# Split message terms written in their own order, and one block of columns built by ScalarE in the third layer

### Which function is being tuned?

```python
edge_index = jnp.stack([src, dst])
h = jnp.maximum(_layernorm(x, axis=-1), 0.0)
x = x + _L0_gnn_ref(h, edge_index, ...)   # sheaf messages: MLP of both ends, two reflections, scattered to src and dst
...
x = x + _L1_gnn_ref(h, src, dst, edge_weight)
# msg = w * xi * xj / (5 + 0.9 * xi + 0.1 * xj), summed by src
...
x = x + _L2_gnn_ref(h, edge_index, ...)   # GCN: sum of h[row] * norm by dst, then an MLP of the nodes
...
x = x + _L3_gnn_ref(h, edge_attr_16, ..., edge_index)
# weights of an edge from its attributes (16 -> 128 -> 256), message = h[src] @ weights, summed by dst
```

### What does the change do?

The terms of the messages are computed by operations whose innermost dimension runs over the tiles. They write the 16-bit terms in their own order and read the float32 messages with a stride, where before they read in the order of the messages and wrote with a stride. In the third layer ScalarE makes the fourth block of columns, as `relu(1 - |digit - value|)` in two passes through a scratch buffer, and VectorE makes three. The load of the low digits waits for the first pick instead of for VectorE's columns.

```diff
 # ScalarE, first layer: the first term
-                    last = nc.scalar.activation(part_h[:, 0, d].rearrange("p c t -> p t c"), m[:, :, d, :], ACT.Copy)
+                    last = nc.scalar.activation(part_h[:, 0, d], m[:, :, d, :].rearrange("p t c -> p c t"), ACT.Copy)
 # VectorE, first layer: the second term
-                    v.tensor_tensor(part_h[:, 1, 0].rearrange("p c t -> p t c"), m[:, :, 0, :],
-                                    part_h[:, 0, 0].rearrange("p c t -> p t c"), ALU.subtract).then_inc(s_split0, 1)
+                    v.tensor_tensor(part_h[:, 1, 0], m[:, :, 0, :].rearrange("p t c -> p c t"), part_h[:, 0, 0],
+                                    ALU.subtract).then_inc(s_split0, 1)
 # VectorE, second layer: split3
-                parts = [part_b[:, q].rearrange("p c t -> p t c") for q in range(3)]
-                c.link(v.tensor_copy(parts[0], msg), lambda: meanwhile(5))
-                c.link(v.tensor_tensor(mt[:, :, 0, :], msg, parts[0], ALU.subtract), lambda: meanwhile(6))
-                c.link(v.tensor_copy(parts[1], mt[:, :, 0, :]), lambda: meanwhile(7))
-                c.link(v.tensor_tensor(parts[2], mt[:, :, 0, :], parts[1], ALU.subtract), lambda: meanwhile(8))
+                parts = [part_b[:, q] for q in range(3)]
+                across = msg.rearrange("p t c -> p c t")
+                rest = mt[:, :, 0, :].rearrange("p c t -> p c t")
+                c.link(v.tensor_copy(parts[0], across), lambda: meanwhile(5))
+                c.link(v.tensor_tensor(rest, across, parts[0], ALU.subtract), lambda: meanwhile(6))
+                c.link(v.tensor_copy(parts[1], rest), lambda: meanwhile(7))
+                c.link(v.tensor_tensor(parts[2], rest, parts[1], ALU.subtract), lambda: meanwhile(8))
 # SyncE, third layer: load_low2
-                        sp.wait_ge(s_oht[2], 2 * i + s - 1)
+                        sp.wait_ge(s_picked[2], (2 * i + s) * UN[2] + 1)
 # ScalarE, third layer
+                away = packed16[0:NP, 0:PT[2] * EP]
+                def column2(i, s, chunk):
+                    act.wait_ge(s_lob[2][s], (i + 1) * 16)
+                    act.wait_ge(s_picked[2], (chunk + 1) * UN[2])
+                    act.wait_ge(s_column, chunk + 1)
+                    nc.scalar.activation(away, digits_of(2, s)[0:NP, 0, :], ACT.Abs, bias=row_lo[:, B - 1:B],
+                                         scale=-1.0).then_inc(s_away, 1)
+                    act.wait_ge(s_away, chunk + 1)
+                    nc.scalar.activation(oht[2][:, s, B - 1, :], away, ACT.Relu, bias=ones[0:NP, 0:1],
+                                         scale=-1.0).then_inc(s_column, 1)
+                def rows2_of(i, s):   # the two row copies of before, unchanged
...
-                with act.Fori(0, PAIRS) as i:
-                    for s in range(2):
...
+                column2(0, 0, 0)
+                with act.Fori(0, PAIRS - 1) as i:
+                    column2(i, 1, 2 * i + 1)
+                    rows2_of(i, 0)
+                    column2(i + 1, 0, 2 * i + 2)
+                    rows2_of(i, 1)
+                column2(PAIRS - 1, 1, CHUNKS - 1)
+                for s in range(2):
+                    rows2_of(PAIRS - 1, s)
 # VectorE, third layer: chunk2
-                        columns(2, i_next, 1 - s, chunk + 1, (2, 3))
+                        columns(2, i_next, 1 - s, chunk + 1, (2,))
 # TensorE, pick
+                if n == 2 and u == 0:
+                    pe.wait_ge(s_column, chunk + 2)
```

More of the change, by code:

```diff
@@ L317, in gnn_program @@
         s_ohs = sem("s_ohs")
+        s_away = sem("s_away")
+        s_column = sem("s_column")
         s_turned = sem("s_turned")
@@ new lines, in rows2_of @@
+                def rows2_of(i, s):
+                    act.wait_ge(s_gat[2][s], (i + 1) * ((CT - PT[2]) * 16))
+                    nc.scalar.activation(wide[:, bass.ds(i * (2 * CT) + s * CT, CT - PT[2]), :],
+                                         gat[:, s, 0:CT - PT[2], 0:C], ACT.Copy).then_inc(s_gfree[2], 1)
+                    act.wait_ge(s_folded[2], (2 * i + s + 1) * UN[2] + RING[2])
+                    nc.scalar.activation(wide[:, bass.ds(i * (2 * CT) + (s * CT + CT - PT[2]), PT[2]), :],
+                                         p_folded[s][0:EP, 0:PT[2] * C].rearrange("p (t c) -> p t c", c=C),
+                                         ACT.Copy, scale=1.0 / SCALE16).then_inc(s_put_in[2], 1)
@@ L959, in sorted_order @@
                 act.sem_inc(s_gfree[2], 2)
                 act.sem_inc(s_put_in[2], 2)
-                with act.Fori(0, PAIRS) as i:
-                    for s in range(2):
[L963 to L970, removed]
+                act.sem_inc(s_column, 1)
@@ L1471, in columns @@
                                                ALU.is_equal)
-                    if blocks[-1] == B - 1:
+                    if blocks[-1] == (B - 2 if n == 2 else B - 1):
                         last.then_inc(s_oht[n], 1)
@@ L1758, in scan2 @@
                     scan_block(Chain(dve, s_chain[2], o * 2).link, o)
-                columns(2, 0, 0, 0, range(B))
+                columns(2, 0, 0, 0, range(B - 1))
                 with dve.Fori(0, LAG) as i:
```

### What does the profiler show before the change?

How to read it: one execution, slowest core, us unless ns; L and a number is a source line. 1 busy time by engine, 2 the same in 40 slices (tenths; PEclk the granted TensorE clock), 3 DMA queues, 4 the chain that set the end, 5 groups by cost and what they waited for, 6 DMA issues and landing times. The chain is left out here.

```text
span 3446.2 us, 55150 instructions
## 1 busy us (share of the span) xinstructions
PE 2705.8 (79%) x15942; PEld 2134.5 (62%) x15942; DVE 2779.3 (81%) x5714; ACT 1208.5 (35%) x2268; POOL 2284.3 (66%) x2358
## 2 busy tenths in 40 slices
PE   5519989898999804999999996888847888879892
PEld 5507777676777604888888884444415666656661
DVE  8757989888797829999999996888825898888883
ACT  0005656565564403666666662000001211212220
POOL 0277777777676267777777773655534777777774
PEclk8557999999998957999999998999956999999896
DMA  3031111111111022222111112333301221211211
GB/s 115 9 109 17 19 32 18 31 18 33 15 18 30 18 53 75 25 24 26 25 24 26 24 21 57 110 111 109 95 18 35 38 49 36 55 46 41 49 36 24
DMA packets 154215, 147.75 MB, mean 43 GB/s; under 512 B 62464, under 2 KB 136198, under 8 KB 150973
## 3 DMA queue, kind: packets, MB, share of 16 engines
q1 hardware_dynamic: 85628, 123.39, 12.4%
q0 software_dynamic: 68544, 23.89, 6.7%
HBM read 117.10 MB, written 30.02 MB: 43 GB/s over the span
## 5 line engine op out<-in xcount | busy, mean ns | idle before, releaser
L658 POOL DMA_INDIRECT gat<-table,istage x1800 | 1873.1, 1041 | 585.4 <-issue 493.7
L1919 PE MATMUL p_ends<-onehot,stat_m 128*112 128x448 bf16 x4000 | 975.2, 398 | 43.7 <-DVEq L1719 32.9
L1919 PEld LDWEIGHTS p_ends<-onehot,stat_m 128*112 128x112 bf16 (+1 forms) x4000 | 889.9, 305 | 109.4 <-issue 82.8
L1119 DVE TENSOR_SCALAR onehot<-iota_lo,lstage 128x448 bf16<-128x448 f16 x1000 | 360.3, 373 | 95.3 <-PE p_ends L1919 95.2
L658 POOL DMA_INDIRECT gat<-table2f,istage x200 | 208.3, 1042 | 149.1 <-ACT wide L964 95.0
L853 ACT ACTIVATE hid<-p_pair,b1c 128x512 f32<-128x512 f32 x200 | 126.5, 684 | 497.1 <-PE p_pair L2249 497.1
L2115 PE MATMUL p_pair<-stat_m,tabs 112*112 112x512 f16 x800 | 196.7, 390 | 62.8 <-DVE stat_m L1470 62.8
L1999 PEld LDWEIGHTS p_pair<-w,hid 128*128 128x128 f32 x1600 | 209.8, 205 | 50.5 <-issue 48.8
L788 ACT ACTIVATE ea<-iota_lo,lstage 128x448 f16<-128x448 f16 x200 | 122.1, 658 | 331.9 <-PE p_ends L1919 266.1
L1470 DVE TENSOR_SCALAR stat_m<-onehot,row_lo 112x1536 f16<-112x1536 f16 (+1 forms) x400 | 185.9, 516 | 44.3 <-DVE wide L1827 25.7
L1999 PE MATMUL p_pair<-w,hid 128*128 128x32 f32 x1600 | 216.3, 287 | 0.0
(11 more groups left out here) (330 smaller groups left out, 5361.5 us busy)
## 6 DMA issues: line engine op xcount, KB each, us to landing
onehot<-digits_t SPq DMA_DIRECT2D x100, 336.0 KB, 4.0
gat<-table,istage POOLq DMA_INDIRECT x1800, 2.4
running<-wide SPq DMA_DIRECT2D x15, 1280.0 KB, 4.7
stat_m<-starts SPq DMA_DIRECT2D x10, 1600.0 KB, 6.4
onehot<-digits_t SPq DMA_DIRECT2D x50, 224.0 KB
stat_m<-digits_t SPq DMA_DIRECT2D x50, 178.5 KB
starts<-wide SPq DMA_DIRECT2D x1, 8000.0 KB, 23.5
packed<-digits_t SPq DMA_DIRECT2D x25, 280.0 KB, 4.3
```

Of the source, the lines that this page charges most:

```text
L658: pool.indirect_dma_start(row(s, t, d), None, table, bass.IndirectOffsetOnAxis(istage[:, s, d, t:t + 1], 0)).then_inc(landed[s], 16)
L1119: row = v.tensor_scalar(onehot_row(4, g, 0, k), iota_lo[0:EP, :], lstage[:, s, 0, t:t + 1], None, ALU.is_equal)
L1919: last = te.matmul(acc, masks[:, s, q, :, g * og + k], onehot_row(ring, g, d, k), start=False, stop=False, skip_group_check=True)
```

### How long did it take before?

| | |
|---|---|
| device time, median of 3 | 3448.83 us |
| the profiled execution | 3448.05 us |
| its span | 3446.2 us |
| TensorE busy | 2705.8 us, 79% |
| VectorE (DVE) busy | 2779.3 us, 81% |
| ScalarE (ACT) busy | 1208.5 us, 35% |
| GpSimd (POOL) busy | 2284.3 us, 66% |
| L788, ACT, 448 float16 elements from `iota_lo` | 658 ns each, x200 |
| L766, ACT, 512 float32 elements | 597 ns each, x50 |
| L774, ACT, 256 elements to `part_h` | 1319 ns each, x50 |
| the three smaller splitting operations of the second layer, L1144, L1145, L1146 | 708, 625, 732 ns each, x50 |
| L658, POOL, indirect gathers from `table` | 1041 ns each, x1800; idle before them 585.4 us, 493.7 of it "issue" |

### What was predicted before the run?

Bounds: ScalarE's unpacking delaying GpSimd in layer one, GpSimd's gathers in layer two, a VectorE-TensorE ring in layer three. 15 + 5 + 25 = 45 us, with small ends from 3449 to 3402 us; 8 in 10 between 3373 and 3430 us.

### What happened to the run time?

Run time went down by 1.4%.

The changed kernel takes 3402.64 us (median of four runs, 3390.13 to 3408.54); the kernel before takes 3448.45 us beside it (3445.82 to 3449.40). The ratio is 0.9864, with a 95% interval of 0.9832 to 0.9896: 47 us or 1.4% faster, with 11 us of uncertainty either way. The changed kernel's runs lie further apart than those of before, 18 us against 4 us.

What follows compares the result with a forecast made beforehand.

Steps and rivals of the forecast that it cites:

- small ends: Whole kernel: unspecified small gains, added to the 45 us sum to reach about 3402 us from 3449 us.
- Strided float32 is as cheap as contiguous: First two layers, VectorE: assumed condition under which it loses 0.83 us per chunk in the first, estimated 1.8 in the second.
- little lies on the path: First two layers: little of VectorE's saved work shortens the time; first layer counted 15 us, from GpSimd's 31.8 us of waits.
- GpSimd keeps its pace: Second layer: GpSimd issues gathers without a break, so it stays at 15 us per chunk despite VectorE's saved work.
- the tail: Second layer's end: 5 us gained there.
- the ring loses 0.6 us: Third layer, VectorE and TensorE: one block of columns less shortens the 6.97 us period; 0.5 us counted per chunk, 25 us.
- ScalarE keeps up: Third layer: ScalarE's two passes over 1536 elements take an estimated 3.2 us after each fold, just within the period.
- The way to slower: Third layer: fold, row copy, Abs, Relu and pick form a ring, period about 7.8 us, kernel near 3470 us; slower: chance 0.08.

Runs made afterwards that it cites:

- The parts alone: Kernel before with only the first layer's terms written in their own order: 3416.79 us; with only the third layer's fourth block of columns on ScalarE: 3422.96 us; before: 3451.73 us.

### Why was the prediction right in its sum and wrong in its terms?

The predicted time, 3402 us, was met (3402.64 us), and partly by luck. Its parts, 45 us in sum, lead from 3449 to 3404 us; the last 2 us, for small ends, have no working and weren't found: the fourth layer took 817.4 us before and 819.2 us after. The parts, forecast and measured by the layers of the profiled executions: first layer 15 and 33.6 us gained, second layer 5 us gained and 7.9 us lost, third layer 25 and 28.1 us gained. The first part was too small by 19 us and the second too large by 13 us: two misses of opposite sign, most of which cancelled.

**The main cause.** Two short pieces of work left the rings that set a chunk's time. In the first layer it is ScalarE's float16 copy of the messages: 1319 ns when it wrote with a stride, 674 ns when it writes in order. With this one operation changed alone the kernel took 3420.60 us against 3451.73 us, and a chunk 16.72 instead of 17.26 us. In the third layer it is one of four blocks of one-hot columns, 0.6 us, moved from VectorE to ScalarE: with this alone the kernel took 3422.96 us against 3451.73 us, and in the changed kernel a chunk takes 6.34 or 6.53 us instead of 6.97 us.

**Strided float32 is as cheap as contiguous.** Held in one of two operations. The second layer's last difference reads one float32 buffer, `mt`, with a stride and writes bfloat16 in its own order: 415 ns, where a contiguous float32 product takes 421 ns. The first layer's difference has the same form, reads the buffer `m` with the same stride and writes float16: 598 ns, so 0.66 us went there and not the forecast 0.83 us. The second layer's first difference also reads `m`, writes float32 with a stride, and takes 606 ns. So the 0.2 us may lie in the read of `m` or in what runs beside it; that the strided write costs them isn't shown. The second layer's four operations got 1.65 us shorter in a chunk and not 1.8 us. Neither size mattered to the time. The Trainium skill, on the page "SBUF — State Buffer", in the section on door 1, the DMA port swizzle, says that each access which crosses into a new 16-byte line pays a penalty. The trace doesn't bear this out for every such read: float32 read 128 bytes apart shows none in the operation of 415 ns.

**First layer: little lies on the path; 15 us.** This is the step that was mis-sized. It counted GpSimd's waits for ScalarE's unpacking, 31.8 us, and took 15 us of them as the price. They were a consequence: with ScalarE's copy alone 0.3 us of them were left, in the changed kernel 16.1 us, and the first layer took nearly the same time in both (983.3 and 980.1 us). ScalarE's copy stands ahead of the packing that TensorE's transposes wait for, and the row for it was in the trace before (total us, times, longest; 300 to 1240 us):

```profile
PE p_xt L1975 <- ACT packed L885: 44.9, 44, 1.1
```

In the changed kernel:

```profile
PE p_xt L2005 <- ACT packed L887: 21.9, 46, 0.5
```

The same copy also held up the packing behind it: that fell from 699 to 420 ns without being touched. Both together take 0.54 us from a ring of 17.26 us, 27 us in 50 chunks, and the layer fell by 33.6 us; the rest lies where its blocks end, behind which the changed kernel's TensorE had the lower clock for shorter. That VectorE's part lies off the path was right: changed alone it gave a ratio of 1.0001 (0.9991 to 1.0011). With ScalarE's part in place it shortens the gathers, 1071 to 1032 ns, where GpSimd had become nearly the limit; whether this is worth time the medians (3416.79 and 3420.60 us) don't settle.

**Second layer: GpSimd keeps its pace; 5 us for the tail.** The mechanism was right; the small rest didn't come. The new order of this layer alone gave a ratio of 1.0000 (0.9988 to 1.0012), and 55 us of new waits for gathers took up the freed time. With one gather of eleven left out of each chunk of the changed kernel the layer went from 869.3 to 825.1 us. The pace itself wasn't quite constant: the layer got 7.9 us longer in the changed kernel and 5.1 us in the kernel with this part alone, while the four other kernels with the old order of this layer took 1.2 to 3.4 us more than before. From the first chunk's reciprocal on VectorE to the last one's, the five kernels with the old order took 743.5 to 745.4 us, the two with the new one 747.1 and 749.9 us. So the new order seems to cost 2 to 6 us here, by single executions; the time of the whole kernel doesn't show it, with an interval of 4 us either way.

**Third layer: the ring loses 0.6 us, ScalarE keeps up; 25 us.** Right. The period was forecast as 6.4 us, and periods of 6.34 and 6.53 us follow one another; 24.9 us of the layer's 28.1 us lie between the first chunk and the last. The two passes were estimated at 3.2 us, though 0.95 ns for each of twice 1536 elements makes 2.9 us; they took 1576 and 1575 ns, 3.15 us. In the chunk shown they end 0.2 us before VectorE's block does, so ScalarE has next to nothing in hand here.

**The way to slower, near 3470 us, if ScalarE's passes cost 2.2 us each and hold back its row copies.** It did not come about, since they cost 1.58 us. GpSimd did wait as long for ScalarE's row copies as before, 99.0 us against 95.0 us, without holding up the layer.

**What stays open.** The parts alone gave 35 and 29 us between their medians, 64 us together, and the whole 46 us. The second layer may have a few us of the gap. By the three ratios the parts sum to 61 us and the whole is 47 us, each with 7 to 11 us of uncertainty, so there may be no gap at all. Single runs with the first layer's new order differ by up to 31 us, and TensorE's granted clock goes with them: the two slowest of ten (3439.27 and 3437.73 us) had 0.871 and 0.872 of full speed, the other eight (3408.61 to 3426.32 us) 0.876 to 0.880. In the profiles a pause of TensorE with 34 us of low clock behind it takes about 8 us more than one with 10 or 14 us; what decides between them isn't known.

### What carries over to other kernels?

Look for the ring that a chunk goes round, engine by engine, and price a change by what it takes out of that ring; a wait of some other engine that the change also shortens is a sign, not the price. Here 0.65 us less on ScalarE in each of 50 chunks, on an engine busy for 35% of the span, was worth 31 us, and 83 us less of busy time on VectorE, busy for 81%, was worth nothing (31 us in the first layer, 52 us in the second, each taken alone). Where one engine issues its work without a break over a whole layer, as GpSimd did with its gathers in the second, look for work to take from that engine: here that was worth 44 us. And write 16-bit terms in their own order: in all five operations that wrote them with a stride, moving the stride to the float32 read took off between 0.33 and 0.85 us of 0.71 to 1.32 us.

### What did the runs show of the hardware?

GpSimd's small copies and gathers take longer at the moments when VectorE multiplies two bfloat16 inputs, its mask products. In the second layer of the changed kernel (timeline: start us, us, engine):

```profile
1712.42 1.09 DVE L1164 TENSOR_TENSOR stat_m<-part_b,hmask_s 128x1792 bf16<-128x1792 bf16 x1
1713.03 0.76 POOL L650 COPY istage<-ends 128x32 int32 x1
...
1713.94 1.60 POOL L660 DMA_INDIRECT gat<-table,istage  x1 [0.16 <-POOL istage L650]
...
1714.85 1.09 DVE L1164 TENSOR_TENSOR stat_m<-part_b,hmask_s 128x1792 bf16<-128x1792 bf16 x1
```

The copy of indices takes 0.22 us elsewhere in this layer (214 ns at least) and the gather 0.94 us. Of 47 copies between 1260 and 2010 us 39 overlap a mask product, with a median of 0.75 us; in the kernel before none of 48 did. With less of its own work VectorE came round to its mask products just as GpSimd copied its indices, in chunk after chunk: the median copy went from 300 to 752 ns, and all copies of the layer together from 14.5 to 34.2 us, on the engine that sets the pace. The gathers themselves got 6.6 us shorter. That this is what made the layer a few us longer is read from the traces; no run moved the copy alone. The Trainium skill, on the page "GPSIMD Engine Reference", section 1, Specifications, says that GpSimd shares its access to SBUF with VectorE and contends with VectorE instructions that have two SBUF inputs or run in a two-port mode. The trace agrees: L1164 has two SBUF inputs, and the copy beside it took 0.76 us.

An operation on ScalarE that writes 16-bit values with a stride takes twice as long as one that reads float32 with it (1319 and 674 ns for 256 elements), and the packing behind it is recorded longer too (699 and 420 ns), though nothing in it was changed.
